# A four-layer graph network in one kernel: attention masks compared in the transposed layout, and another release, row loop and softplus in its state-space scan

## The chip, the cores and the metric

The kernel runs on one core of one Trainium2 chip. The metric is the time of one launch on the device, in microseconds (us). The engines are named as in the profile: PE (TensorE; PEld is its weight load), DVE (VectorE), ACT (ScalarE), POOL (GpSimd) and SP (SyncE, which here issues the DMA transfers).

## The reference, cut to what matters

`x` is 4096 x 128, `adj` 4096 x 4096 with entries 0 and 1. Four graph layers follow one another, each in a residual with a layer norm:

```python
x = _layernorm(x + _L0(x, h0, a, temp, adj))         # attention, two products with the softmax U
x = _layernorm(x + _L1(x, adj, weight, bias))        # d^-1/2 (adj + I) d^-1/2 @ (x @ weight) + bias
x = _layernorm(x + _L2(x, adj, gcn_w, gcn_b, ...))   # relu(adj @ x @ gcn_w + gcn_b), norm, state space
x = _layernorm(x + _L3(x, adj, W, B))                # weights from adj taken as distances
# in _L0
feat_1 = x @ a[:F]
feat_2 = x @ a[F:]
e = leaky_relu(feat_1 + feat_2.T, 0.2)
U = softmax(where(adj > 0, e, NEG_INF), axis=1)
prop_u = U @ x                                       # feat is made of x and prop_u
pu = U @ feat
# in _L2, 256 inner rows, 16 states, 4096 steps in time
dt = softplus(dbc[:, :8] @ w_dt + b_dt)
dA = exp(dt * A);  dBu = dt * B * u
hst = dAt * hst + dBut;  y_t = hst @ Ct
```

## The kernel before, in words

**Factorised softmax.** exp(leaky_relu(f1+f2)) is exp(f1)exp(f2) where f1+f2 > 0, and exp(0.2 f1)exp(0.2 f2) elsewhere. So the kernel needs two 0/1 masks of each row tile of 128 graph rows: `s1` = adj and (f1+f2 > 0), and `s2` = adj without s1. A product with a mask takes the mask's transpose as PE's weights: `s1T`, `s2T` and `mT` (all of adj) are fp8, 128 x 4096 for a tile, two of each in turn.

**Stages.** There are 32 row tiles. Stage A makes the masks and the first product with U, and stores `s1T` and `mT` to HBM. Stage B loads them again and makes the second product. Stage C (layer 1) and stage D (the graph part of layer 2) load `mT` and multiply. Stage M is the state-space part. A last path for general adjacency matrices runs only if `flag` says that an entry is neither 0 nor 1 or that the factors spread too far; with these inputs it doesn't run.

**Stage A** (DVE's step in block `vector`, PE's in `tensor`, ACT's in `scalar`, SP's in `sync`), per tile: SP loads 128 rows of adj into `adjt` (L876). PE transposes its upper halves as bf16 (L966, 4 groups of 8), and ACT copies each group to `mT` as fp8 (L1134). DVE counts entries that are neither 0 nor 1 (L1296, with a running sum in `cnt`), then compares f2, a row held on all partitions (`f2row`), with -f1, one scalar a partition, and multiplies by adj (L1298) into `s1r`. PE transposes `s1r` (L987), ACT copies it to `s1T` (L1142). DVE XORs `mT` and `s1T` to `s2T` (L1316, as 1024 words of four entries). PE multiplies with `s1T` (L977) and `s2T` (L994) one tile behind. Then come tails: ACT's `ta` (L1126), DVE's `sums` (L1327 to L1334), on every second tile DVE's `pair` (L1344 to L1357) which makes `feat` of two tiles, ACT's high parts of the next factors (L1147, L1148), and DVE's `low` parts (L1363).

```python
ch(v.scalar_tensor_tensor(out=s1r[:, par, :], in0=adjt[:, par, :], scalar=0.0, in1=adjt[:, par, :],
                          op0=ALU.is_gt, op1=ALU.not_equal, accum_out=cnt[:, bass.ds(it, 1)]))
v.scalar_tensor_tensor(out=s1r[:, par, :], in0=f2row[:, 0:N], scalar=nf1[:, bass.ds(it, 1)], in1=adjt[:, par, :],
                       op0=ALU.is_gt, op1=ALU.mult).then_inc(S["a_s1"], 1)
```

**Stages B, C, D.** In B, DVE XORs the masks of tile `it` (L1435), then takes the tail of the tile before (L1415 to L1400) and a low part (L1444, L1445); PE multiplies with `s1T` (L1012) and `s2T` (L1016). In C and D the product is L1049 and the tail begins with L1456 and L1474. D has the front of the first state-space chunk between its last tiles (tables `PE_D`, `ACT_D`, `DVE_D`).

**Stage M.** Four chunks of 1024 time steps; in a chunk 32 steps, one for each half of the 256 inner rows and each of the 16 states, 128x1024 each. In a step ACT makes the decay exp(dt A) in PSUM (L443), POOL `dBu` = dtu * B (L487, the B row on all partitions), DVE the scan `hh` (L525), then a copy of its last column to `state` (L516) and `hC` = hh * C (L519); PE adds up `hC` over the states (L373). The tables `PE_AHEAD`, `ACT_AHEAD` and `DVE_AHEAD` say after which step which part of the next chunk's front is taken: convolution taps (L332), projections, and the softplus, in which ACT makes exp(-|.|), 1+that (`w`) and its log, and DVE four operations of 128x2048 (L495, L499, L502, L504), the last of which is `dtu` = dt * u. SP broadcasts the B row (L302) and the C row (L305) of each step into a ring of four, in eight steps before and 24 in the loop's body, stores the next chunk's rows (L294), and sends a finished chunk's rows out (L313) after ACT has scaled them (L464). POOL's product waits for `hC` of the step before the last:

```python
g.wait_ge(S["m_h"], c * PER + (i + 1))
g.wait_ge(S["m_hC"], c * PER + (CR["m_hC"] + i - 2))
passed(g)
g.tensor_tensor(dBu[:, i % 2, :], half(dtu4, a, h), BC[:, i % NB, 0, :], ALU.mult).then_inc(S["m_dBu"], 1)
```

Of the kernel before, what the change touches and what calls it, by code (L numbers as in the profile page):

```python
# [85 lines left out]
def build(nc, A, out):  # L86
    ctx = ExitStack()
    with ctx:
# [201 lines left out]
        def mamba_sync(q, c0, part=None):  # L290
# [4 lines left out]
            def steps(c, a, lo, hi, more):  # L295
                if lo == 0:
                    q.wait_ge(S["m_bcS"], c * 16 + (CR["m_bcS"] + 16))
# [1220 lines left out]
```

## Time and profile before

| | |
|---|---|
| median of 3 runs | 1667.48 us (1666.23 to 1674.14) |
| profiled execution | 1678.3 us |
| its span in the trace | 1676.4 us |
| busy: PE, DVE, ACT, POOL | 1335.5, 1273.8, 723.9, 347.4 us |
| bytes moved by DMA | 310.76 MB |
| stages in the span: A, B, C, D, M | 51-522, 522-766, 766-910, 910-1086, 1086-1676 us |

A row of a timeline is: start, duration, engine, line, operation, out<-in by the names of the buffers, then the idle time of that engine before it and what ended that. Several tiles share a buffer, so the names are of buffers: the scan's result is shown as `y`, `hC` as `mT`, the B and C rows as `adjt`, `dBu` as `s2T`, `dtu` as `feat`, the tails of a tile as `tails`. A row of a group of instructions is: line, engine, operation, shape, count, then busy time and mean ns of one, then idle time of the engine just before them with what ended it.

### The profile page before, as it was taken

To read this page: it belongs to the slowest core of one execution; us is meant where nothing else is said; L and a number is where in the kernel's file an instruction comes from. 1 tells how busy PE (TensorE), PEld (TensorE's weight loads), DVE (VectorE), ACT (ScalarE), POOL (GpSimd) and SP (SyncE) were. 2 spreads that over 40 slices of the span, in tenths; PEclk is the share of its full clock that TensorE was granted. 3 is DMA by queue.
4 is the path that set the end of the run, shared out by engine and by line. 5 is a ranking of instruction groups with operands and counts; after the bars stand their busy time and mean duration, and the time that the engine had idled before them with its cause. 6 is when DMAs were issued, how large, how long until landed. Compare 5 with 4: busy or idle time off the path is not lost.

```text
span 1676.4 us, 29749 instructions
## 1 busy us (share of the span) xinstructions
PE 1335.5 (80%) x9426; PEld 955.3 (57%) x9426; DVE 1273.8 (76%) x2058; ACT 723.9 (43%) x1079; POOL 347.4 (21%) x202
## 2 busy tenths in 40 slices
PE   6288988888888999997998997789477766956454
PEld 5177777777776999996887776533133232313122
DVE  3799999999995666664554323699987996898795
ACT  3666756666662111111222255436434723652321
POOL 0000000000000000000000000165645663564562
PEclk8589999999998999998998999889878978987898
DMA  5156655555543434432332222577647864774772
GB/s 181 75 209 233 236 225 225 225 225 225 225 175 131 158 143 152 158 135 101 123 122 94 113 90 98 179 259 255 242 150 262 284 222 167 257 267 164 266 275 88
DMA packets 82397, 310.76 MB, mean 185 GB/s; under 512 B 10521, under 2 KB 19489, under 8 KB 78241
## 3 DMA queue, kind: packets, MB, share of 16 engines
q1 hardware_dynamic: 82338, 310.11, 51.4%
q8 instruction: 21, 0.34, 0.1%
q14 instruction: 38, 0.31, 0.1%
HBM read 273.88 MB, written 36.19 MB: 185 GB/s over the span
## 4 chain that ended last, share of the span: by engine, by line
PE 40%; DVE 24%; issue 23%; ACT 5%; POOL 3%; DMA 2%; DVEq 2%; SPq 0%; ACTq 0%; POOLq 0%
PE PS L1049 9%; PE PS L1012 7%; PE PS L1016 7%; DVE mT L519 4%; DVE y L525 4%; PE PS L994 3%; POOL s2T L487 3%; PE PS L373 3%; DVE s2T L1316 2%; PE PS L332 2%; ACT PS L443 1%; PE PS L381 1%; PE PS L987 1%; DVE s1r L1296 1%; PE PS L1032 1%
## 5 line engine op out<-in xcount | busy, mean ns | idle before, releaser
L373 PE MATMUL PS<-mT,idf 128*128 128x512 f32 x512 | 286.2, 697 | 165.4 <-DVE mT L519 165.4
L487 POOL TENSOR_TENSOR s2T<-feat,adjt 128x1024 f32<-128x1024 f32 x128 | 321.0, 2508 | 420.1 <-DMA adjt<-scratch_bc 212.4
L525 DVE TENSOR_TENSOR_SCAN y<-PS,state,s2T 128x1024 f32<-128x1024 f32 x128 | 299.1, 2338 | 40.8 <-POOL s2T L487 20.8
L373 PEld LDWEIGHTS PS<-mT,idf 128*128 128x128 f32 x512 | 102.1, 215 | 345.4 <-DVE mT L519 250.3
L443 ACT ACTIVATE PS<-y2b,Aneg 128x1024 f32 (+1 forms) x128 | 142.1, 1116 | 249.9 <-DVE y L525 224.8
L1049 PE MATMUL PS<-y,mT 128*128 128x256 f16 x2048 | 244.8, 281 | 4.1 <-DVE y L1445 2.0
L1049 PEld LDWEIGHTS PS<-y,mT 128*128 128x128 fp8e4 x2048 | 204.3, 101 | 35.3 <-issue 5.6
L519 DVE TENSOR_TENSOR mT<-y,adjt 128x1024 f32<-128x1024 f32 x128 | 177.2, 1385 | 19.5 <-PE PS L373 19.5
L1142 ACT ACTIVATE s1T<-PS 128x1024 fp8e4<-128x1024 bf16 x128 | 130.7, 1023 | 134.7 <-PE PS L987 134.7
L994 PE MATMUL PS<-y,s2T 128*128 128x262 f16 x1024 | 151.3, 295 | 8.8 <-DVE s2T L1316 8.7
L1296 DVE SCALAR_TENSOR_TENSOR s1r<-adjt 128x4096 bf16<-128x4096 f32 x32 | 141.6, 4424 | 9.1 <-DVE deg L1334 5.1
L977 PE MATMUL PS<-y,s1T 128*128 128x262 f16 x1024 | 139.3, 279 | 9.7 <-DVE y L1280 8.3
L1298 DVE SCALAR_TENSOR_TENSOR s1r<-f2row,nf,adjt 128x4096 bf16<-128x4096 f32 x32 | 143.5, 4484 | 3.8
L1134 ACT ACTIVATE mT<-PS 128x1024 fp8e4<-128x1024 bf16 x128 | 127.4, 1022 | 25.5 <-PE PS L966 25.3
L987 PE MATMUL PS<-idb,s1r 128*128 128x128 bf16 x1024 | 86.9, 234 | 56.4 <-DVE s1r L1298 56.0
L1012 PE MATMUL PS<-y1b,s1T 128*128 128x256 f16 x1024 | 119.6, 276 | 7.2 <-DVE y2b L1363 7.2
L994 PEld LDWEIGHTS PS<-y,s2T 128*128 128x128 fp8e4 x1024 | 101.0, 104 | 29.9 <-issue 12.2
L1016 PE MATMUL PS<-y2b,s2T 128*128 128x256 f16 x1024 | 117.0, 273 | 0.0
L1156 ACT ACTIVATE rstd<-mv,sc 128x1 f32<-128x1 f32 x96 | 28.3, 295 | 204.7 <-DVE mv L1397 204.7
L1012 PEld LDWEIGHTS PS<-y1b,s1T 128*128 128x128 fp8e4 x1024 | 101.4, 99 | 20.0 <-issue 7.5
L987 PEld LDWEIGHTS PS<-idb,s1r 128*128 128x128 bf16 x1024 | 74.4, 106 | 67.3 <-DVE s1r L1298 61.4
L977 PEld LDWEIGHTS PS<-y,s1T 128*128 128x128 fp8e4 x1024 | 95.4, 99 | 27.7 <-issue 12.3
(201 smaller groups left out, 1526.8 us busy)
## 6 DMA issues: line engine op xcount, KB each, us to landing
adjt<-scratch_bc SPq DMA_DIRECT2D x256, 512.0 KB, 4.5
adjt<-in_adj_dram SPq DMA_DIRECT2D x32, 2048.0 KB, 7.7
mT<-scratch_mT SPq DMA_DIRECT2D x96, 512.0 KB, 3.2
scratch_s1T<-s1T SPq DMA_DIRECT2D x32, 512.0 KB, 2.7
scratch_mT<-mT SPq DMA_DIRECT2D x32, 512.0 KB, 3.9
s1T<-scratch_s1T SPq DMA_DIRECT2D x32, 512.0 KB, 3.6
tails<-in_L_gnn_h_dram SPq DMA_DIRECT2D x32, 64.0 KB, 1.7
out_dram<-s1r SPq DMA_DIRECT2D x4, 512.0 KB, 3.8
```

The source lines that it names most:

```text
L373: ins = p.matmul(PS[:, sums_at(h) + b, :], idf[:], hC[i % NHC][:, b * BANK:(b + 1) * BANK], start=False, stop=(n == DS - 1))
L443: s.activation(decay(i), half(dt4, a, h), ACT.Exp, scale=Aneg[:, h, n:n + 1]).then_inc(S["m_dA"], 1)
L487: g.tensor_tensor(dBu[:, i % 2, :], half(dtu4, a, h), BC[:, i % NB, 0, :], ALU.mult).then_inc(S["m_dBu"], 1)
L519: v.tensor_tensor(hC[i % NHC], hh[:, i % 4, :], BC[:, i % NB, 1, :], ALU.mult).then_inc(S["m_hC"], 1)
L525: v.tensor_tensor_scan(hh[:, i % 4, :], decay(i), dBu[:, i % 2, :], state[:, i:i + 1], ALU.mult, ALU.add).then_inc(S["m_h"], 1)
L977: p.matmul(PS[:, 2 * op, 0:2 * COLS], s1T[:, op, j * P:(j + 1) * P], y1[:, j, :], start=(j == 0), stop=(j == NT - 1))
L987: ins = p.transpose(bank[:, k * P:(k + 1) * P], s1r[:, par, j * P:(j + 1) * P], idb[:])
L994: ins = p.matmul(PS[:, 2 * op + 1, 0:2 * COLS], s2T[:, op, j * P:(j + 1) * P], y2[:, j, :], start=(j == 0), stop=(j == NT - 1))
L1012: p.matmul(PS[:, 2 * par, 0:2 * D], s1T[:, par, j * P:(j + 1) * P], y1b[:, j, :], start=(j == 0), stop=(j == NT - 1))
L1016: ins = p.matmul(PS[:, 2 * par + 1, 0:2 * D], s2T[:, par, j * P:(j + 1) * P], y2b[:, j, :], start=(j == 0), stop=(j == NT - 1))
L1049: ins = p.matmul(PS[:, par, 0:2 * D], mT[:, par, j * P:(j + 1) * P], y[:, j, 0:2 * D], start=(j == 0), stop=(j == NT - 1))
L1296: ch(v.scalar_tensor_tensor(out=s1r[:, par, :], in0=adjt[:, par, :], scalar=0.0, in1=adjt[:, par, :], op0=ALU.is_gt, op1=ALU.not_equal, ac ...
```

## The change

**Stage A.** f1 and f2 come out of PE as two rows (two partitions) and go to HBM. SP broadcasts f1 in groups of 512 entries (four tiles) to `f1g`. In `compare`, DVE compares such a group with -f2 of a block of 128 columns: 32 operations of 128x512 for four tiles, f32 to fp8, eight in each tile's step, one group ahead. Their result already lies as `s1T` does, so s1T is the AND of it with `mT` (1024 words), and XOR gives `s2T` in the same step. The transposes of `s1r`, ACT's copies to `s1T` and the check are gone from A; all four PSUM banks 4 to 7 serve the transposes of adj, two groups of which stand ahead of the first product. SP loads the next adj after the transposes. The first high parts (`high`) and low parts (`firstlow`) are taken for all of y1 and then y2, and `firstlow` stands in DVE's first step.

**Stages B, C, D.** SP loads columns 0 to 2048 of adj again in B, 2048 to 3072 in C and 3072 to 4096 in D, and DVE checks them there, after the XOR in B and at the start of the step in C and D. The reduction of `cnt` over the partitions on POOL and `flag` move to the end of D. SP waits for the last check before it loads the first B and C rows.

**Stage M.** POOL's product waits for the copy of the state column instead of `hC`. SP has one row loop for a chunk, in which the B row is one step ahead of the C row. The chunk's output is sent from ACT's queue. In the softplus of a next chunk ACT adds Identity(1 - w), PE adds the four terms of dt in PSUM with the identity matrix as weights, ACT copies dt, and DVE multiplies each half by u out of PSUM (128x1024), the second half after the next chunk's first scan.

```diff
+                v.tensor_tensor(blocks(s1w, par), blocks(mw, par), overw[g][:, :, q * 32:(q + 1) * 32], ALU.bitwise_and).then_inc(S["a_s1"], 1)
...
+            def compare(g, part):
+                for b in range(8 * part, 8 * part + 8):
+                    ins = v.tensor_scalar(over[g][:, b, :], f1g[:, g, :], nf2[:, b:b + 1], None, ALU.is_gt, saturate=False)
+                ins.then_inc(S["a_c"], 1)
...
-                    ch(v.scalar_tensor_tensor(out=s1r[:, par, :], in0=adjt[:, par, :], scalar=0.0, in1=adjt[:, par, :],
-                                              op0=ALU.is_gt, op1=ALU.not_equal, accum_out=cnt[:, bass.ds(it, 1)]))
-                    v.scalar_tensor_tensor(out=s1r[:, par, :], in0=f2row[:, 0:N], scalar=nf1[:, bass.ds(it, 1)], in1=adjt[:, par, :],
-                                           op0=ALU.is_gt, op1=ALU.mult).then_inc(S["a_s1"], 1)
...
-                        s.activation(s1T[:, par, g * 1024:(g + 1) * 1024], PS[:, 6 + g % 2, :].bitcast(BF16), ACT.Copy, saturate=False).then_inc(S["a_s1E"], 1)
...
+            def check(st, it, par):
+                v.wait_ge(S[f"{st}_adj{par}"], (it - par) * 8 + 16)
+                lo, hi = CHECK[st]
+                a = adjt[:, par, 0:hi - lo]
+                v.scalar_tensor_tensor(out=a, in0=a, scalar=0.0, in1=a, op0=ALU.is_gt, op1=ALU.not_equal, accum_out=cnt[:, "bcd".index(st), bass.ds(it, 1)]).then_inc(S[st + "_chk"], 1)
...
                     masks(it, par, static)
+                    check("b", it, par)
...
-                    g.wait_ge(S["m_hC"], c * PER + (CR["m_hC"] + i - 2))
+                    g.wait_ge(S["m_st"], c * PER + (CR["m_st"] + i - 2))
...
+                row(0, 0)
+                for i in range(PER):
+                    if i + 1 < PER:
+                        row(0, i + 1)
+                    row(1, i)
...
+                    terms = (half(dt4, a, h), lnw[:, h, :], half(dtu4, a, h), ex[:, h, :])
+                    for b in range(TB):
+                        for n, term in enumerate(terms):
+                            ins = p.matmul(PS[:, FRONT + b, :], idf[:], term[:, b * BANK:(b + 1) * BANK], start=(n == 0), stop=(n == 3))
+                    ins.then_inc(S["m_dts"], 1)
...
+                    s.activation(half(dt4, a, h), front[h], ACT.Copy).then_inc(S["m_dtc"], 1)
...
+                        s.activation(w, w, ACT.Identity, bias=1.0, scale=-1.0).then_inc(S["m_sp"], 1)
...
+                    v.wait_ge(S["m_dtc"], c * NH + k + 1)
+                    v.tensor_tensor(half(dtu4, a, k), bank2(FRONT), half(u4, a, k), ALU.mult).then_inc(S["m_dtu"], 1)
...
+PE_AHEAD = {8: range(8), 10: range(8, 16), 12: range(16, 18), 14: range(18, 20), 16: range(20, 22), 18: [22], 20: [23], 26: [24], 28: [25]}
+ACT_AHEAD = {11: [0], 13: [1], 15: [2], 17: [3], 19: [4], 21: [5], 23: [6], 24: [7, 8], 25: [9, 10], 26: [11, 12], 29: [13], 31: [14]}
+DVE_AHEAD = {28: [0]}
```

The first place is DVE's loop body of stage A, an even tile, before; its `y1b` and `y2b` are the next factors, `tp`, `tails`, `deg` the sums. Before:

```order
L1296 SCALAR_TENSOR_TENSOR s1r,cnt<-adjt 128x4096
L70 REGISTER_ALU
L1298 REGISTER_ALU
L1298 SCALAR_TENSOR_TENSOR s1r<-f2row,nf,adjt 128x4096
L1313 REGISTER_ALU
L1315 REGISTER_ALU
L1316 TENSOR_TENSOR s2T<-mT,s1T 128x1024
```

And in the change, the same step of an even tile where it is written out:

```order
L1334 TENSOR_SCALAR s1r<-y2b,nf 128x512 x8
L1359 TENSOR_TENSOR s1T<-mT,f2row 128x1024
L1421 SCALAR_TENSOR_TENSOR y1b<-feat,Es,y1b 128x128
L1421 SCALAR_TENSOR_TENSOR y2b<-feat,Es,y2b 128x128
L1421 SCALAR_TENSOR_TENSOR y1b<-feat,Es,y1b 128x128
L1421 SCALAR_TENSOR_TENSOR y2b<-feat,Es,y2b 128x128
L1385 TENSOR_SCALAR tp<-ta,Ea 128x2
L1387 COPY tp<-PS 128x1
L1388 SCALAR_TENSOR_TENSOR tails<-PS,Eb,ta 128x262
L1390 SCALAR_TENSOR_TENSOR tp<-PS,Eb,tp 128x2
L1392 TENSOR_TENSOR deg<-PS,tp 128x1
L1368 TENSOR_TENSOR s2T<-mT,s1T 128x1024
```

Two operations over 4096 elements have become eight over 512 and one over 1024 words, and the XOR, which stood ahead of the low parts and the sums and belonged to the tile before, now stands behind them and belongs to this tile.

The second place is SP at the end of a chunk in stage M, where its loop's body ends (L272 before). Before:

```order
L302 DMA adjt<-scratch_bc 128x1024
L305 ISA
L305 DMA adjt<-scratch_bc 128x1024
L311 REGISTER_ALU
L313 ISA
L313 DMA out_dram<-s1r 128x8x128
L272 REGISTER_ALU
L272 COMPARE_AND_BRANCH
```

And in the change (L315 is both rows' line, L326 the loop's end):

```order
L312 REGISTER_ALU
L315 DMA adjt<-scratch_bc 128x1024 x2
L312 REGISTER_ALU
L315 DMA adjt<-scratch_bc 128x1024 x3
L326 REGISTER_ALU
L326 COMPARE_AND_BRANCH
```

The transfer to `out_dram` with its wait is gone from SP's queue; the last rows of a chunk are followed by the first of the next.

The third place is DVE in the last steps of a chunk in stage M. Before (two of its four operations of 128x2048, each between `hC` and the next scan, which is L525):

```order
L516 COPY state<-y 128x1
L519 TENSOR_TENSOR mT<-y,adjt 128x1024
L494 ISA
L495 REGISTER_ALU
L495 ISA
L495 SCALAR_TENSOR_TENSOR s1r<-feat,s1r 128x2048
L522 REGISTER_ALU
L525 SCALAR_TENSOR_TENSOR y<-PS,state,s2T 128x1024
L516 COPY state<-y 128x1
L519 TENSOR_TENSOR mT<-y,adjt 128x1024
L497 ISA
L499 TENSOR_TENSOR s1r<-s1r 128x2048
```

And in the change (L562 is `hC`, L568 the scan):

```order
L559 COPY state<-y 128x1
L562 TENSOR_TENSOR mT<-y,adjt 128x1024
L534 ISA
L535 REGISTER_ALU
L535 ISA
L535 TENSOR_TENSOR feat<-PS,y1b 128x1024
L565 REGISTER_ALU
L568 SCALAR_TENSOR_TENSOR y<-PS,state,s2T 128x1024
```

One product out of PSUM stands where the first of the four operations stood, behind a wait for ACT's copy of dt; the three others have no successor but the second product, which stands behind the next chunk's first scan.

## Rows read from the trace of the kernel before

**Rows 1.** Windows: stretch, length, busy time (count) of PE, PEld, DVE, ACT, POOL, then clock, DMA.
```profile
51.00:522.00 471.00, 383.61 (x4064) 327.96 (x4064) 434.00 (x608) 301.75 (x412) 0.00 (x0) 0.91 0.55 208
...
1086.00:1676.00 590.00, 397.01 (x838) 160.25 (x837) 515.06 (x480) 249.22 (x246) 316.34 (x126) 0.86 0.65 224
```

**Rows 2.** Timeline, stage A, DVE: start, duration, instruction, idle before and its releaser.
```profile
340.79 4.42 DVE L1296 SCALAR_TENSOR_TENSOR s1r<-adjt 128x4096 bf16<-128x4096 f32 x1 [0.31 <-issue]
...
349.76 1.22 DVE L1316 TENSOR_TENSOR s2T<-mT,s1T 128x1024 int32<-128x1024 int32 x1
...
350.89 0.34 DVE L1363 SCALAR_TENSOR_TENSOR y1b<-feat,Es,y1b  x1
...
351.94 0.22 DVE L1327 TENSOR_SCALAR tp<-ta,Ea 128x2 f32<-128x2 f32 x1
...
353.16 4.42 DVE L1296 SCALAR_TENSOR_TENSOR s1r<-adjt 128x4096 bf16<-128x4096 f32 x1 [0.35 <-DVE deg L1334]
...
364.29 0.16 DVE L1344 TENSOR_TENSOR tp<-tp 128x2 f32<-128x2 f32 x1 [0.16 <-DVE deg L1334]
...
368.36 4.42 DVE L1296 SCALAR_TENSOR_TENSOR s1r<-adjt 128x4096 bf16<-128x4096 f32 x1 [0.30 <-issue]
```

**Rows 3.** Timeline, stage A, ACT and PE.
```profile
341.19 0.39 ACT L1147 ACTIVATE y1b<-feat,Es  x1
...
342.72 2.84 ACT L1134 ACTIVATE mT<-PS 128x1024 fp8e4<-128x1024 bf16 x3
...
360.12 0.61 PE L966 MATMUL PS<-idb,adjt 128*128 128x128 bf16 x8
...
361.47 0.61 PE L966 MATMUL PS<-idb,adjt 128*128 128x128 bf16 x8
...
511.28 3.80 PE L994 MATMUL PS<-y,s2T 128*128 128x262 f16 x32
```

**Rows 4.** Groups of instructions, VectorE with one input: busy, mean ns, idle before.
```profile
L1476 DVE TENSOR_SCALAR tails<-tails 128x128 f32<-128x128 f32 x32 | 7.2, 226 | 1.1
...
L1356 DVE TENSOR_SCALAR tails<-tails 128x256 f32<-128x256 f32 x16 | 4.7, 295 | 0.5
...
L288 DVE TENSOR_SCALAR tails<-idf,dskip 128x128 f32<-128x128 f32 x2 | 0.4, 264 | 0.0
```

**Rows 5.** Groups of instructions, VectorE's first operation of a tile in B, D, C.
```profile
L1415 DVE SCALAR_TENSOR_TENSOR tails<-PS,g,ta 128x256 f32<-128x256 f32 x32 | 15.5, 483 | 29.7 <-ACT ta L1171 29.7
...
L1474 DVE SCALAR_TENSOR_TENSOR tails<-PS,sc,ta 128x128 f32<-128x128 f32 x32 | 11.2, 350 | 79.1 <-ACT ta L1206 79.0
...
L1456 DVE TENSOR_TENSOR tails<-ta,feat 128x128 f32<-128x128 f32 x32 | 9.3, 292 | 34.9 <-ACT ta L1188 34.9
```

**Rows 6.** Groups of instructions, state-space stage, VectorE: scan and C product.
```profile
L525 DVE TENSOR_TENSOR_SCAN y<-PS,state,s2T 128x1024 f32<-128x1024 f32 x128 | 299.1, 2338 | 40.8 <-POOL s2T L487 20.8 <-ACT PS L443 11.7 <-issue 8.2
...
L519 DVE TENSOR_TENSOR mT<-y,adjt 128x1024 f32<-128x1024 f32 x128 | 177.2, 1385 | 19.5 <-PE PS L373 19.5
```

**Rows 7.** Timeline, state-space stage, VectorE and POOL, two places in a chunk.
```profile
1269.25 2.34 POOL L487 TENSOR_TENSOR s2T<-feat,adjt 128x1024 f32<-128x1024 f32 x1 [1.55 <-DMA adjt<-scratch_bc]
...
1270.05 2.63 DVE L519 TENSOR_TENSOR mT<-y,adjt 128x1024 f32<-128x1024 f32 x1
...
1341.68 1.38 DVE L519 TENSOR_TENSOR mT<-y,adjt 128x1024 f32<-128x1024 f32 x1
...
1342.98 2.28 DVE L495 SCALAR_TENSOR_TENSOR s1r<-feat,s1r 128x2048 f32<-128x2048 f32 x1
...
1343.23 4.22 POOL L487 TENSOR_TENSOR s2T<-feat,adjt 128x1024 f32<-128x1024 f32 x1 [1.26 <-DVE mT L519]
```

**Rows 8.** Timeline and chain of waits, state-space stage, around a chunk's start.
```profile
1254.65 0.42 SPq L313 DMA_DIRECT2D out_dram<-s1r  x1
...
1265.14 2.35 DVE L525 TENSOR_TENSOR_SCAN y<-PS,state,s2T 128x1024 f32<-128x1024 f32 x1 [9.68 <-POOL s2T L487]
...
1279.38 6.89 PE PS L332 x16
```

More of the change, by code:

```diff
@@ L294, in ahead @@
                 q.dma_start(bcd[:, bass.ds(a * T, T)], dbcs[DTR:DTR + 2 * DS, :]).then_inc(S["m_bcS"], 16)
[L295 to L305 removed]
+            if part is not None:
+                return ahead(part, 0, 0)
@@ L306, in steps @@
                     if more and i == SYNC_AHEAD:
                         ahead(0, c + 1, a + 1)
-            def tail(c, a, more, early):
-                early()
-                if not c0:
-                    q.wait_ge(S["m_x3"], c + (CR["m_x3"] + 1))
-                    passed(q)
-                    q.dma_start(out.rearrange("(t p) d -> p t d", p=P)[:, bass.ds(a * TPC, TPC), :], zo).then_inc(S["m_out"], 16)
-            if part is not None:
-                return ahead(part, 0, 0)
-            chunks(q, ahead, 1, steps, tail, c0)
+            if c0:
+                ahead(0, c0, 0)
@@ L318, in mamba_pe @@
+            q.wait_ge(S["d_chk"], NT)
+            with q.Fori(0, NCH - 1) as a:
+                chunk(a + c0 if c0 else a, a, True)
+            chunk(c0 + NCH - 1, NCH - 1, False)
         def mamba_pe(p, c0, part=None):
@@ L385, in mamba_pe @@
                 return ahead(part, 0, 0)
-            chunks(p, ahead, 24, steps, tail, c0)
+            chunks(p, ahead, 26, steps, tail, c0)
         def mamba_scalar(s, ch, c0, part=None):
@@ L474, in mamba_scalar @@
                 s.wait_ge(S["d_xTe"], NT)
-            chunks(s, ahead, 13, steps, tail, c0)
+            chunks(s, ahead, 15, steps, tail, c0)
             ch.close(NCH)
@@ L562, in mamba_vector @@
                 return ahead(part, 0, 0)
-            chunks(v, ahead, 4, steps, tail, c0)
+            chunks(v, ahead, NH, steps, tail, c0)
             ct.close(NCH)
@@ L1365, in low @@
                 ins.then_inc(S["a_low"], 1)
-            tiles(v, step, lag=3)
-            ch.close(NT); ct.close(NT)
+            for it in range(8):
+                step(it, it, it)
+            with v.Fori(1, NT // 8 - 1) as i:
+                for k in range(8):
+                    step(i * 8 + k, k, None)
+            for it in range(NT - 8, NT + 3):
+                step(it, it % 8, it)
+            ct.close(NT)
             ct.begin()
-            ct(v.tensor_reduce(red[:, 0:1], cnt[:], AX_X, ALU.add))
             ct(v.tensor_reduce(red[:, 1:2], deg[:], AX_X, ALU.min))
@@ L1472, in stepD @@
                 ct.begin(it)
+                check("d", it, par)
                 v.wait_ge(S["d_ta"], it + 1)
```

297 lines of the change are left out of this document (168 added, 129 removed).

## The prediction, made before the changed kernel was run

> **What bounds the kernel now.** I read the stretches first: stage A (51 to 522 us) keeps DVE busy for 434.0 of 471.0 us, the state-space stage M (1086 to 1676 us) for 515.1 of 590.0 [rows 1]. Both wait on DVE; stages B, C and D, between them, I took from the idle time in front of DVE's first operation of a tile [rows 5]. Next the timeline of A: two tiles pass between the check that starts at 340.79 and the one at 368.36, so 27.57, or 13.79 us a tile, and DVE is hardly idle: check and threshold to 349.76 (8.97), XOR 1.13, the low parts of two tiles 1.05, the sums 1.2 (0.35 of it a gap), the same again without low parts, then the pair, 4.07 from 364.29 [rows 2]. ACT and PE wait in A [rows 3]. In M a step is scan 2.34, state copy, C product `hC` 1.385 on average [rows 6]; with nothing beside it the same shape costs 1.22 (the XOR, 128x1024 with two inputs) [rows 2]. So 0.165 a step is lost, and what runs beside it is POOL's product, 2.34 long, which starts 0.17 after `hC` has released it (1341.68+1.38 against 1343.23) and so ends when the next `hC` is under way [rows 7]. Every chunk also begins with a stall of nearly 10 us, 9.68 in the one shown [rows 8].
>
> **Stage A.** Removed per tile: check and threshold, 8.97. Moved, not removed: the check. Added: 8 compares 128x512, one AND, which costs what the XOR costs, 1.14. A compare is not in the trace. A one-input operation goes from 226 ns at 128 elements to 295 at 256, 0.54 ns an element [rows 4]; the two-input ones above go at (4.42-1.22)/3072 = 1.04 [rows 2]. At 0.54 a compare is 295+138 = 433 ns, plus 38 for a scalar read from a tile (264 against 226) [rows 4], 0.47 in all; consecutive operations start 0.09 before the former's end (349.76+1.22 against 350.89) [rows 2], so some 0.40 each, 3.2 a tile. If the new operation with its fp8 output ran at 1.04, it would be 0.25 more, 0.65, 5.2 a tile. I take 0.40, since its kind is that of the 226 and 295 rows. By the Trainium skill's "VectorE: DVE Perf Modes" (section on the TRN2 errata), such an operation takes 58 cycles plus half the elements, an estimate of 0.33 us; A would then be 7 us shorter, since only odd tiles end on DVE. The 295 at 256 elements speaks against it (the rule gives 194).
>
> An odd tile is then DVE's sum: 3.2 + 1.14 + sums 0.9 + XOR 1.14 + pair 3.8 (4.07 less the gap of 0.30 behind it) = 10.2. On an even tile the AND waits longer: ACT begins only after the pair, takes 1.5 to its first transpose copy (341.19 to 342.72) and then four copies, 2.84 for three [rows 3], 5.3 to 5.8 in all; behind it stand AND, low parts, sums and XOR, so 10.1 too. PE comes close: two groups of eight transposes cost 1.35 between 360.12 and 361.47 with eight matmuls among them, so 4 x 1.35 for the transposes with the first product, 3.80 for the second [rows 3]: 9.2, where the s1r transposes are gone. Per tile 13.79 - 10.2 = 3.59 for 24 tiles, 86. The last four have no compares and run at PE's 9.2: 18. The first four lose 4 x 8.97 and take 64 compares (25.6) and four ANDs: -6; firstlow and a shorter end, -5. **A: -115.** Bounds: -143 if PE sets the pace of all 28 tiles (28 x 4.59 = 128, and 15 at both ends); -75 with the slow compare, which adds 2 to every odd tile (24 in all) and 0.25 to each of the first 64 (16).
>
> **The check in B, C, D.** Priced from its own row: 4.42 for 4096, 1.04 ns an element less: 2.4 for 2048, 1.4 for 1024, its fixed part included. In B DVE is idle 29.7/32 = 0.93 us a tile [rows 5]. So 1.5 stays, x 32 = **+47**. In C, 1.4 against 34.9/32 = 1.09, **+9**. In D, 79.1/32 = 2.47 on average, which hides it in most tiles; near the end, where the first chunk's front fills DVE, it does not, and the front's softplus got two ACT operations: **+8**. Bounds for the three: +20 if DVE's other gaps hide half of it, +115 if nothing is hidden (32 x 5.2 us of checks is 166, less the idle that must remain).
>
> **Stage M.** (1) Release by the column copy. POOL is asked while `hC` has just begun, gets its inputs when `hC` ends, and is done about when the next scan is. Of 0.165 x 128 = 21 I take **-19**; both ends: 0, and -21. (2) The row loop. Now the output's transfer is issued at 1254.65 on SP, behind the wait for the normalised rows; the new chunk's B and C rows stand behind it, and the scan starts 9.68 us late [rows 8]. On ACT's queue that wait holds up no row. The scan's idle time behind POOL and "issue", 20.8 + 8.2 [rows 6], goes: **-29**. Late next is ACT, which issues a transfer (0.42, as SP's) per chunk behind its scaling. (3) Softplus. Four 128x2048 operations a chunk, 2.28 each with 0.08 less at the seam [rows 7], x 3 chunks in M = -26. In their place DVE takes two products 128x1024 out of PSUM, each 1.2, and the chain to the first of them is late: PE's 16 fp32 matmuls take about the 6.89 of the 16 at 1279.38 [rows 8], half of it before each product, and then ACT's copy; against steps of 3.4 that is 4.5 a chunk of waiting, the first product included, and 1.1 for the second. **-10**; -18 if the chain is hidden, +10 if each half stalls in full. (4) Added: POOL's all-reduce and the last check stand ahead of the first rows, +3; ACT's issues +2; PE bursts in front of the sums that `hC` waits for, +2. **M: -51**, bounds -65 and 0.
>
> **Sum.** -115 + 47 + 9 + 8 - 51 = -102. The profiled execution took 1678.3 (span 1676.4), so 1576; it lies 10.8 above the median of 1667.48, and that offset stays: **1565 us**.
>
> **Rivals.** *First, the compare at one element a cycle* (two-input speed). The fp8 output is a type that no one-input row of A has. Then A is at -75: 1605. Against it: both one-input rows of A's kind fit 0.54 an element. *Second, slower: POOL takes the pair first.* At 1269.25 POOL had begun 0.8 before `hC`, and `hC` took 2.63 instead of 1.22 [rows 7]: the later one waits. If the new release lets POOL start before `hC` in every step, each pays 1.4 more than the free 1.22, 1.24 more than now: +159 in place of -19, so 1565 + 178 = 1743. It costs more than the change brings from 102/1.4 = 73 of the 128 steps on. Against it: `hC` follows the copy on its own engine at once, while POOL starts 0.17 after its release. For it: `hC` may be held by the sums on PE. The Trainium skill's "SBUF — State Buffer" (section "Who interferes with whom") calls the pair of ports that DVE and GpSimd share an exclusive lock held for the whole instruction, whoever starts first. The trace agrees: `L495` first, and POOL's product took 4.22 instead of 2.34 [rows 7]. *Third, the checks hide in B* because DVE's tail there is a chain with gaps: 1565 - 45 = 1520. Against it: the chain's gaps lie inside the chain, and the check stands in front of it. *Fourth, M gives nothing*: the chunk's stall only changes what ends it (the first B row instead of SP's), or the new PE, ACT, DVE chain costs what the old operations did, or ACT's decay comes late: 1565 + 50 = 1615.
>
> **Chances and numbers.** Forecast with the terms as summed: 0.74; slow compare 0.10; POOL first 0.05; checks hidden 0.04; M without gain 0.07. The likeliest time is 1565. The range: downward the bounds of A (28 more) and of M and B (some 10 each, not all together): 1528; upward the slow compare, 1605, and the nearer part of the fourth rival: 1610. Outside lie POOL first, most of the hidden checks and a part of the fourth. About 0.5%, 8 us, is what a measurement of this kernel can tell from no change. Faster by more than that are all cases but the second rival: 0.93; within it 0.02 (POOL first in some 70 steps); slower 0.05.
>
> **What will show it.** In A: two tiles in 20 to 21 us; compare rows of 0.45 to 0.5 us (0.7 is the first rival), the AND ended by ACT's last copy on even tiles, and PE near 90% busy. In B: 8.8 us a tile, DVE without idle before its tail, PE waiting for the XOR. In M: `hC` at 1.22 to 1.25 on average, POOL's product at 3.5 rather than 2.5 (its wait for the pair is inside it); `hC` at 2.6 is the second rival. No idle time of 8 to 10 us in front of a chunk's scans; the L525 row's idle time behind POOL under 5. In the last steps of a chunk a wait of DVE for the copy of dt out of PSUM, 3 to 5 us long. The prediction is wrong if A saves less than 85, if B grows by less than 25 or more than 65, or if M's stretch is longer than 555 us.

## The result: 3.3% faster, outside the predicted range

The changed kernel takes 1615.46 us (1611.86 to 1621.24, 4 runs) against 1670.81 (1666.23 to 1675.29, 4 runs): a ratio of 0.9672, 95% interval 0.9629 to 0.9715. Forecast were 1565 and a range of 1528 to 1610. The sign was right; of the gain that was forecast, half came.

The stages can be cut at the same instructions in both traces. The view of one line gives count, least, median and greatest duration in ns, and the starts of the first and the last one. Of the kernel before (first products of B and of C, ACT's first tail operation in C and in D, the scan):

```profile
L1012 PE MATMUL PS<-y1b,s1T x1024: 272/273/422, 522.3 to 754.6; 128*128 128x256 f16 x171
...
L1049 PE MATMUL PS<-y,mT x2048: 269/273/422, 767.8 to 1077.8; 128*128 128x256 f16 x187
...
L1188 ACT ACTIVATE ta<-PS x32: 277/277/278, 774.1 to 903.5; 128x128 f32<-128x128 f32 x32
...
L1206 ACT ACTIVATE ta<-PS,sc x32: 357/367/368, 917.3 to 1078.1; 128x128 f32<-128x128 f32 x32
...
L525 DVE TENSOR_TENSOR_SCAN y<-PS,state,s2T x128: 2316/2336/2351, 1086.3 to 1649.2; 128x1024 f32<-128x1024 f32 x128
```

And of the changed kernel, the same five:

```profile
L1066 PE MATMUL PS<-y1b,s1T x1024: 269/273/421, 407.7 to 678.8; 128*128 128x256 f16 x171
...
L1103 PE MATMUL PS<-y,mT x2048: 269/273/421, 691.9 to 1042.6; 128*128 128x256 f16 x187
...
L1233 ACT ACTIVATE ta<-PS x32: 277/277/279, 698.0 to 847.2; 128x128 f32<-128x128 f32 x32
...
L1251 ACT ACTIVATE ta<-PS,sc x32: 355/367/369, 859.5 to 1042.9; 128x128 f32<-128x128 f32 x32
...
L568 DVE TENSOR_TENSOR_SCAN y<-PS,state,s2T x128: 2317/2342/2351, 1062.9 to 1586.0; 128x1024 f32<-128x1024 f32 x128
```

| stretch | before | after | difference | forecast |
|---|---|---|---|---|
| A: first check or compare (51.0, 51.5) to B's first product | 471.3 | 356.2 | -115.1 | -115 |
| B: to C's first product | 245.5 | 284.2 | +38.7 | +47 |
| C: to the first tail of D | 149.5 | 167.6 | +18.1 | +9 |
| D: first to last tail | 160.8 | 183.4 | +22.6 | +8 |
| last tail of D to the first scan | 8.2 | 20.0 | +11.8 | +3 |
| first scan to the end of the span (1676.4, 1613.4) | 590.1 | 550.5 | -39.6 | -54 |
| sum | | | -63.5 | -102 |

(The forecast's M, -51, stands here as +3 for its start and -54 for its steps.)

**Stage A** in the timeline of the changed kernel, two tiles from 235.20 to 255.28:

```profile
235.20 3.26 DVE L1334 TENSOR_SCALAR f2row<-y2b,nf 128x512 fp8e4<-128x512 f32 x8 [0.25 <-issue]
...
240.79 1.23 DVE L1359 TENSOR_TENSOR s1T<-mT,s1r 128x1024 int32<-128x1024 int32 x1 [2.33 <-ACT mT L1187]
...
245.14 3.25 DVE L1334 TENSOR_SCALAR f2row<-y2b,nf 128x512 fp8e4<-128x512 f32 x8
...
248.30 1.22 DVE L1359 TENSOR_TENSOR s1T<-mT,s1r 128x1024 int32<-128x1024 int32 x1
...
255.28 3.25 DVE L1334 TENSOR_SCALAR f2row<-y2b,nf 128x512 fp8e4<-128x512 f32 x8
```

Eight compares in 3.26 us (forecast 3.2), an AND that waits 2.33 for ACT's last copy on the even tile and not at all on the odd one, 20.1 us for two tiles where [rows 2] had 27.57. The last four tiles have no compares. Two of them still take 19.7:

```profile
361.85 1.23 DVE L1359 TENSOR_TENSOR s1T<-mT,f2row 128x1024 int32<-128x1024 int32 x1 [5.56 <-ACT mT L1187]
...
381.58 1.23 DVE L1359 TENSOR_TENSOR s1T<-mT,f2row 128x1024 int32<-128x1024 int32 x1 [5.56 <-ACT mT L1187]
```

DVE has 6.5 us less to do there and waits for ACT's copy instead. So by these rows the side of PE and ACT is almost as long as DVE's sum, and a cheaper compare would have brought only some 0.2 us a tile more (20.1 against 19.7 for two).

**Where the rest went**, in the groups of instructions (PE's product in C and D, `hC`, the check, DVE's first tail operation in B):

```profile
L1103 PE MATMUL PS<-y,mT 128*128 128x256 f16 x2048 | 247.4, 282 | 46.2 <-DMA mT<-scratch_mT 44.1 <-DVE y L1512 2.0
...
L562 DVE TENSOR_TENSOR mT<-y,adjt 128x1024 f32<-128x1024 f32 x128 | 174.2, 1362 | 17.0 <-PE PS L399 17.0
...
L1457 DVE SCALAR_TENSOR_TENSOR adjt<-adjt 128x1024 f32<-128x1024 f32 (+1 forms) x96 | 151.4, 1577 | 11.4 <-DVE xn L1466 6.3 <-issue 3.0
...
L1482 DVE SCALAR_TENSOR_TENSOR tails<-PS,g,ta 128x256 f32<-128x256 f32 x32 | 15.4, 480 | 0.0
```

PE now waits 44.1 us for loads of `mT` in C and D; before it was 2.0:

```profile
L1049 PE MATMUL PS<-y,mT 128*128 128x256 f16 x2048 | 244.8, 281 | 4.1 <-DVE y L1445 2.0 <-DMA mT<-scratch_mT 2.0
```

`hC` is at 1362 ns, hardly below the 1385 of [rows 6], and DVE no longer waits in front of B's tail (0.0, where [rows 5] has 29.7). The load of `mT` itself, in the view of DMA issues (KB, median us to landing), before and after:

```profile
mT<-scratch_mT SPq DMA_DIRECT2D x96, 512.0 KB, 3.2
```

```profile
mT<-scratch_mT SPq DMA_DIRECT2D x96, 512.0 KB, 5.0
```

In the timeline of stage C one sees why. SP issues the check's columns (L948) first, and that issue waits for a check; the load of `mT` (L979) follows 0.5 later, and PE has by then been waiting for the one before it:

```profile
774.28 0.33 SPq L948 DMA_DIRECT2D adjt<-in_adj_dram  x1
...
774.80 0.33 SPq L979 DMA_DIRECT2D mT<-scratch_mT  x1
...
775.66 3.65 PE L1103 MATMUL PS<-y,mT 128*128 128x256 f16 x32 [1.95 <-DMA mT<-scratch_mT]
```

Over the whole of C (691.9 to 859.5) SP's queue waits 127.4 us for checks, in the view of waits (sum, times, longest):

```profile
SPq L216 <- DVE adjt L1457: 127.4, 32, 9.3
```

**The start of the state-space stage.** POOL ends the reduction at 1047.1, and its first product begins 13.34 later, behind nothing that the profile names; the scan waits 15.38 for it:

```profile
1046.71 0.39 POOL L1134 PARTITION_ALL_REDUCE stat<-red  x1 [195.70 <-DVE red L1561]
...
1060.44 4.63 POOL L526 TENSOR_TENSOR s2T<-feat,adjt 128x1024 f32<-128x1024 f32 x2 [13.34 <-issue]
...
1062.86 4.65 DVE L568 TENSOR_TENSOR_SCAN y<-PS,state,s2T 128x1024 f32<-128x1024 f32 x2 [15.38 <-POOL s2T L526]
```

In between, POOL's queue shows only this, with nothing else until 1060.44:

```profile
L526 POOLq MODIFY_POOL_CONFIG  x2: 11/11/11, 1047.9 to 1047.9; - x2
```

That is a change of POOL's configuration, 12.5 us ahead of the product. The same pair stands in B, in front of POOL's first operation there, in the trace of before and in that of the changed kernel (timeline, with the row of the configuration from the view of its line):

```profile
523.18 0.37 POOL L1070 PARTITION_ALL_REDUCE stat<-red  x1 [482.96 <-DVE red L1375]
...
536.61 0.34 DVE L1400 TENSOR_SCALAR xn<-tails,mv,rstd 128x128 f32<-128x128 f32 x1
...
L1076 POOLq MODIFY_POOL_CONFIG  x2: 11/11/11, 537.2 to 537.2; - x2
...
544.67 1.60 POOL L1076 TENSOR_TENSOR xs<-xn,b1row 128x128 f32<-128x128 f32 x2 [21.12 <-issue]
```

```profile
421.88 0.35 DVE L1466 TENSOR_SCALAR xn<-tails,mv,rstd 128x128 f32<-128x128 f32 x1
...
L1127 POOLq MODIFY_POOL_CONFIG  x2: 11/11/11, 422.5 to 422.5; - x2
...
430.15 0.44 POOL L1127 TENSOR_TENSOR xs<-xn,b1row 128x128 f32<-128x128 f32 x1 [389.47 <-issue]
```

Most of the 21.12 us before is no gap of POOL: its operand `xn` is there only at 536.95. From the change of configuration on it is 7.5 us before and 7.6 in the changed kernel, there after 389 us without work on POOL. Nothing waits for POOL at either place.

**The steps.** Two of the places where POOL's product (L526) stands ahead of `hC` (L562):

```profile
1088.57 3.06 POOL L526 TENSOR_TENSOR s2T<-feat,adjt 128x1024 f32<-128x1024 f32 x1 [0.37 <-DVE state L559]
...
1089.41 3.30 DVE L562 TENSOR_TENSOR mT<-y,adjt 128x1024 f32<-128x1024 f32 x1
...
1113.05 2.36 POOL L526 TENSOR_TENSOR s2T<-feat,adjt 128x1024 f32<-128x1024 f32 x1 [0.38 <-DVE state L559]
...
1113.76 2.74 DVE L562 TENSOR_TENSOR mT<-y,adjt 128x1024 f32<-128x1024 f32 x1 [0.98 <-PE PS L399]
```

Plain steps have `hC` at 1.21, as forecast, and a step takes 3.44. But at 1089.41 one `hC` directly follows another, POOL had been waiting since 1088.57, and gets the pair when the first `hC` ends: 3.30. At 1113.76 `hC` had waited for sums on PE, and POOL had begun at 1113.05: 2.74. Over all 128 the longest is 3.31, and some three in a chunk are above 2.7.

One more operation of DVE pays, the small product `nb` of the norm, in each chunk but the last. Before, and in the changed kernel behind a product of POOL that began at 1221.05:

```profile
1250.54 0.17 DVE L553 SCALAR_TENSOR_TENSOR nb<-mv,rstd 128x8 f32<-128x8 f32 x1
```

```profile
1221.05 2.97 POOL L526 TENSOR_TENSOR s2T<-feat,adjt 128x1024 f32<-128x1024 f32 x1 [0.47 <-DVE state L559]
...
1221.96 2.09 DVE L596 SCALAR_TENSOR_TENSOR nb<-mv,rstd 128x8 f32<-128x8 f32 x1
```

The 39.6 us that the steps gained can be added up from the groups of instructions. The first scan's own wait is left out: 3.6 us for ACT before, 15.4 after.

| DVE, from the first scan on | before | after | difference |
|---|---|---|---|
| scan's idle time | 37.2 | 12.6 | -24.6 |
| softplus: four operations of 128x2048; two products and their waits (4.5) | 27.2 | 11.8 | -15.4 |
| `hC` and its waits | 196.7 | 191.2 | -5.5 |
| `nb` | 0.7 | 6.4 | +5.7 |
| sum | | | -39.8 |

Of the softplus, one of the four operations before and the two products after (window from the first scan on):

```profile
L502 DVE TENSOR_TENSOR y2b<-y2b,s1r 128x2048 f32 x3 | 6.8, 2277 | 0.0
```

```profile
L535 DVE TENSOR_TENSOR feat<-PS,y1b 128x1024 f32 x6 | 7.3, 1209 | 4.5 <-ACT y2b L449 4.5
```

PE's granted clock in these steps rose from 0.86 to 0.94. What that is worth was not tried apart; DVE's waits for PE in front of `hC` fell by 2.5 (19.5 to 17.0).

### The profile page after: what moved, and what is told of

The parts are those of the page before. It is cut to its first block and busy times, and to the rows that moved or that the text cites. A ratio compares the mean times of both kernels' runs of the same rounds, so it can differ in the third digit from the quotient of the medians.

```text
span 1613.4 us, 27792 instructions
## 1 busy us (share of the span) xinstructions
PE 1267.9 (79%) x8498; PEld 893.1 (55%) x8498; DVE 1252.6 (78%) x2435; ACT 609.7 (38%) x965; POOL 409.1 (25%) x202
## 5 line engine op out<-in xcount | busy, mean ns | idle before, releaser
L526 POOL TENSOR_TENSOR s2T<-feat,adjt 128x1024 f32<-128x1024 f32 x128 | 381.3, 2980 | 156.5 <-DVE state L559 117.2
L399 PE MATMUL PS<-mT,idf 128*128 128x512 f32 x512 | 254.2, 630 | 125.9 <-DVE mT L562 125.9
L568 DVE TENSOR_TENSOR_SCAN y<-PS,state,s2T 128x1024 f32<-128x1024 f32 x128 | 299.2, 2340 | 28.0 <-POOL s2T L526 15.4
L1103 PE MATMUL PS<-y,mT 128*128 128x256 f16 x2048 | 247.4, 282 | 46.2 <-DMA mT<-scratch_mT 44.1
L399 PEld LDWEIGHTS PS<-mT,idf 128*128 128x128 f32 x512 | 93.8, 196 | 281.7 <-DVE mT L562 196.3
L562 DVE TENSOR_TENSOR mT<-y,adjt 128x1024 f32<-128x1024 f32 x128 | 174.2, 1362 | 17.0 <-PE PS L399 17.0
L1040 PE MATMUL PS<-y,s1T 128*128 128x262 f16 x1024 | 135.4, 280 | 52.3 <-DVEq L1393 25.6
L1127 POOL TENSOR_TENSOR xs<-xn,b1row 128x128 f32 (+1 forms) x32 | 14.5, 453 | 632.7 <-issue 389.5
L1457 DVE SCALAR_TENSOR_TENSOR adjt<-adjt 128x1024 f32<-128x1024 f32 (+1 forms) x96 | 151.4, 1577 | 11.4 <-DVE xn L1466 6.3
L1049 PE MATMUL PS<-y,s2T 128*128 128x262 f16 x1024 | 123.5, 277 | 2.7 <-DVE y L1324 2.7
L1070 PEld LDWEIGHTS PS<-y2b,s2T 128*128 128x128 fp8e4 x1024 | 100.2, 98 | 11.6
L1026 PE MATMUL PS<-idb,adjt 128*128 128x128 bf16 x1024 | 76.1, 225 | 4.8 <-ACT mT L1187 4.8
L1026 PEld LDWEIGHTS PS<-idb,adjt 128*128 128x128 bf16 x1024 | 68.3, 101 | 8.7 <-issue 5.2
```

What stands on the lines that cost most here:

```text
L399: ins = p.matmul(PS[:, sums_at(h) + b, :], idf[:], hC[i % NHC][:, b * BANK:(b + 1) * BANK], start=False, stop=(n == DS - 1))
L562: v.tensor_tensor(hC[i % NHC], hh[:, i % 4, :], BC[:, i % NB, 1, :], ALU.mult).then_inc(S["m_hC"], 1)
L568: v.tensor_tensor_scan(hh[:, i % 4, :], decay(i), dBu[:, i % 2, :], state[:, i:i + 1], ALU.mult, ALU.add).then_inc(S["m_h"], 1)
L1026: ins = p.transpose(bank[:, k * P:(k + 1) * P], tops[:, par, j * P:(j + 1) * P], idb[:])
L1040: p.matmul(PS[:, 2 * op, 0:2 * COLS], s1T[:, op, j * P:(j + 1) * P], y1[:, j, :], start=(j == 0), stop=(j == NT - 1))
L1049: ins = p.matmul(PS[:, 2 * op + 1, 0:2 * COLS], s2T[:, op, j * P:(j + 1) * P], y2[:, j, :], start=(j == 0), stop=(j == NT - 1))
```

## The experiments

Each of e1 to e5 and e7 is the changed kernel with one edit; e8 has three of them together, e9 builds on e8, and e10 and e11 on e9. The stages by the cuts above, in us:

| kernel | B starts | B | C | D | to first scan | scan to end | median of runs |
|---|---|---|---|---|---|---|---|
| changed | 407.7 | 284.2 | 167.6 | 183.4 | 20.0 | 550.5 | 1615.5 |
| e1_mt_first | 403.9 | 283.4 | 157.3 | 170.6 | 21.0 | 555.7 | 1594.5 |
| e2_reduce_late | 408.6 | 283.2 | 167.5 | 182.3 | 7.3 | 553.8 | 1601.1 |
| e3_hc_release | 406.5 | 284.1 | 167.0 | 181.7 | 20.2 | 552.6 | 1612.5 |
| e4_hc_first | 404.6 | 283.3 | 167.4 | 185.8 | 19.9 | 542.3 | 1606.4 |
| e5_out_on_sp | 405.0 | 283.5 | 170.6 | 185.6 | 19.5 | 567.0 | 1624.4 |
| e7_no_checks | 406.9 | 244.1 | 148.4 | 164.2 | 13.9 | 554.2 | 1531.9 |
| e8_three | 404.9 | 283.7 | 157.4 | 170.9 | 7.7 | 545.1 | 1572.2 |
| e9_check_in_a | 425.6 | 255.5 | 159.6 | 170.8 | 7.4 | 543.8 | 1565.5 |
| e10_two_places | 428.6 | 254.9 | 159.7 | 171.3 | 7.1 | 544.2 | 1565.0 |
| e11_hc_and_a | 424.2 | 255.0 | 159.7 | 171.5 | 7.3 | 554.5 | 1573.8 |

Against the kernel before, the ratios and intervals are 0.9555 (0.9525 to 0.9586) for e1, 0.9588 (0.9557 to 0.9619) for e2, 0.9654 (0.9622 to 0.9686) for e3, 0.9628 (0.9600 to 0.9657) for e4 and 0.9714 (0.9676 to 0.9751) for e5; e3 and e4 overlap with the changed kernel's own, so of these two the stages speak. A stage is read from one execution: the steps of the changed kernel, e1, e2 and e7, which have the same instructions, lie between 550.5 and 555.7.

**The order of two loads (e1).**

```diff
-                    entries(st, it, par, static)
                     if static == 0:
                         q.wait_ge(S[prev + "_prod"], NT)
...
                     q.dma_start(mT[:, par, :].bitcast(U8), stM[bass.ds(it, 1)]...
+                    entries(st, it, par, static)
```

> In stages C and D each tile's load of mT is issued ahead of the load of the check's columns instead of behind it and behind its wait for a check; nothing else. Theory 1 (the mT load is late because it queues behind the check's load and shares the transfer engines with it; PE waited 44.1 us for it): C goes from 167.6 us (first product of C to first tail of D) to about 152 and D from 183.4 to about 165, so about 1580 to 1590 us in all. Rival (DVE's own check sets the tile: 1.2 us more on a chain that was 4.2 long): C and D stay within 5 us, DVE waits for the check's columns instead, 1610 to 1620 us.

C lost 10.3 us and D 12.8, and PE's wait for `mT` went from 44.1 to 3.0:

```profile
L1103 PE MATMUL PS<-y,mT 128*128 128x256 f16 x2048 | 244.6, 280 | 5.3 <-DMA mT<-scratch_mT 3.0 <-DVE y L1512 2.0
```

Theory 1 holds, with some 5 us less in each stage than expected. SP's wait for checks in C fell from 127.4 to 24.7 us, while the load itself still takes 4.4 (median), so what PE had waited for was the late issue more than a slow transfer. What stays, 7.8 in C and 9.8 in D against the kernel before, is near the price of the check that was forecast (9 and 8); some 3 of D's are there without any check (e7).

**The reduction behind the scan (e2).**

```diff
-            g.wait_ge(S["s_red"], 3)
-            g.partition_all_reduce(stat[:], red[:], P, RMAX).then_inc(S["s_red"], 1)
             mamba_gpsimd(g, 0)
+            g.wait_ge(S["s_red"], 3)
+            g.partition_all_reduce(stat[:], red[:], P, RMAX).then_inc(S["s_red"], 1)
...
```

DVE's two operations that make `flag` of it move behind the stage as well.

> POOL's reduction over the partitions and the flag move from the start of the state-space stage to behind it; the wait for the last check stays ahead of the first B rows. Theory 2 (POOL needs some 13 us between the reduction and its first product, the 13.34 'issue' in the changed kernel's trace, as 21.12 stood behind the reduction in the kernel before): the first scan starts about 8 us after the last tile of D instead of 20, some 12 us less, about 1603 us. Rival (the first scan is late because the first B rows are loaded only after the last check): the start stays 16 to 20 us behind D, 1610 to 1620 us.

The first scan starts 7.3 us behind D's last tail, 0.9 sooner than in the kernel before, and POOL's product now waits for its row alone:

```profile
1041.63 0.37 ACT L1251 ACTIVATE ta<-PS,sc 128x128 f32<-128x128 f32 x1 [0.84 <-PE PS L1103]
...
1046.45 4.65 POOL L526 TENSOR_TENSOR s2T<-feat,adjt 128x1024 f32<-128x1024 f32 x2 [196.58 <-DMA adjt<-scratch_bc]
...
1048.89 4.65 DVE L568 TENSOR_TENSOR_SCAN y<-PS,state,s2T 128x1024 f32<-128x1024 f32 x2 [3.62 <-POOL s2T L526]
```

So without the reduction in front the wait for the last check costs nothing, and the 12.7 us came with the reduction on POOL. The Trainium skill's "GPSIMD Engine Reference" (section 2.1, Instruction dispatch) says that the first call of a freshly loaded piece of POOL code pays a load of some 6 us that no instruction shows. The rows agree with the kind, a change of POOL's configuration and then nothing; by their measure it is 7.5 to 7.6 in B of both kernels and 12.5 in front of the first scan. That it is a load of code no run shows.

**Who releases POOL (e3, e4, e11).**

```diff
-                    g.wait_ge(S["m_st"], c * PER + (CR["m_st"] + i - 2))
+                    g.wait_ge(S["m_hC"], c * PER + (CR["m_hC"] + i - 2))
```

> POOL's product waits for hC again, as in the kernel before; all else as changed. Theory 3 (the column copy saves 0.165 us in each of about 110 plain steps, 18 us, but lets POOL take the pair ahead of three hC a chunk, 2.1 + 1.5 + 1.6 us each, 19 us): hC back at 1.38 to 1.40 on average without the cases of 2.7 to 3.3 us, plain steps 3.6 instead of 3.44, total within 6 us of the changed kernel, 1609 to 1622. Rival (the release is worth what was forecast, and the missing time lies elsewhere): 15 to 20 us slower, 1630 to 1636.

Back to the old release, the steps take 552.6 instead of 550.5, a difference within the 5 us by which equal steps differ: as the change stands, the column copy is worth nothing that these runs can tell, and not 19. In e4 the copy stays, and POOL is held where it would overtake:

```diff
+                    if i in (1, EARLY + 1):
+                        g.wait_ge(S["m_hC"], c * PER + (CR["m_hC"] + i - 1))
+                    else:
                         g.wait_ge(S["m_st"], c * PER + (CR["m_st"] + i - 2))
+                    if not isinstance(c, int) or c * PER + i > 2:
+                        g.wait_ge(S["m_y"], c * PER + (i - 2))
```

> POOL's product keeps the release by the column copy, but waits also for the sums on PE that the hC beside it waits for, and at the two places of a chunk where two hC follow one another it waits for the second of them. Theory 3: no hC above 2 us, hC at 1.22 to 1.25 on average, state-space stage 12 to 19 us shorter, about 1598 to 1604 us. Rival (the blocked hC are hidden, since the scan behind them waits for ACT's decay or for POOL anyway): hC falls to 1.25 but the total stays within 4 us of the changed kernel's 1615.

In the groups, the scan and `hC`:

```profile
L573 DVE TENSOR_TENSOR_SCAN y<-PS,state,s2T 128x1024 f32<-128x1024 f32 x128 | 299.2, 2340 | 37.9 <-POOL s2T L531 20.1 <-ACT PS L476 17.8
...
L567 DVE TENSOR_TENSOR mT<-y,adjt 128x1024 f32<-128x1024 f32 x128 | 155.9, 1219 | 16.5 <-PE PS L399 16.5
```

And the changed kernel's scan:

```profile
L568 DVE TENSOR_TENSOR_SCAN y<-PS,state,s2T 128x1024 f32<-128x1024 f32 x128 | 299.2, 2340 | 28.0 <-POOL s2T L526 15.4 <-ACT PS L476 12.6
```

`hC` falls from 174.2 to 155.9 us in all, the whole 18.3 that theory 3 asked for. But the scans wait 9.9 more for POOL and ACT (37.9 against 28.0), so the steps gain 8.2, and all four runs (1605.3 to 1607.9) lie below those of the changed kernel (from 1611.9). Expectation and rival each got half: less than the 12 to 19, more than 4. `nb` is not held back by this edit and still takes 2.08.

**The output's queue (e5).** The transfer goes back to SP, after the eighth pair of rows of the next chunk.

```diff
                 for i in range(PER):
+                    if i == EARLY and not c0 and not first:
+                        send(c - 1, a - 1)
...
```

> The finished chunk's output is sent from SP again, after the eighth row pair of the next chunk as in the kernel before, instead of from ACT; the row loop stays one loop. Theory (the wait for the normalised rows on SP held up the rows of every new chunk: three stalls of 8 to 10 us): the scan's idle time behind POOL or 'issue' comes back with 24 to 29 us, total 1638 to 1645. Rival (the loop without a break removed the stall, wherever the output is sent from): within 6 us of 1615.

The steps took 16.5 us more, the runs 9: the profiled execution (1633.1) was the longest of four with a median of 1624.4. The stall is there again, with the mechanism as forecast: SP sends at 1229.21, the rows come behind it, POOL waits 11.05 for its row and the scan 6.46 (5.02 and 5.20 in the two other chunks):

```profile
1229.21 0.42 SPq L310 DMA_DIRECT2D out_dram<-s1r  x1
...
1236.26 2.34 POOL L531 TENSOR_TENSOR s2T<-feat,adjt 128x1024 f32<-128x1024 f32 x1 [11.05 <-DMA adjt<-scratch_bc]
...
1238.63 2.35 DVE L573 TENSOR_TENSOR_SCAN y<-PS,state,s2T 128x1024 f32<-128x1024 f32 x1 [6.46 <-POOL s2T L531]
```

That is 17 of the 29 us of [rows 6]; for the rest, the order of the rows in the one loop was not tried apart. The number expected was too large, the rival's 6 too small.

**Without the checks (e7).** `entries` and `check` return at once, the waits for the last check are gone.

> Left out: the check of adj's entries and the loads for it, in B, C and D, and the wait for the last check. The output doesn't need them with these inputs. Theory: they cost what B, C and D grew by, 39 + 18 + 23, and little at the start of the state-space stage, where POOL's reduction still stands: B 245, C 150, D 161 us, total 1533 to 1540. Rival (part of the growth in C and D is not the checks, but the softplus in D's front and other shifts): C and D together above 320, total above 1545.

83.5 us less: the moved check costs twice what the scan's steps gained. B, C and D are within 4 us of the kernel before, so nothing else in the change lengthened them by more than some 3 us, in D; that this is the front's softplus with its two more ACT operations was not tried apart. The start of the state-space stage shrank too, by 6.1 us, which was not expected. The reduction stands in front here as well, but the first product comes 7.62 us behind it instead of 13.34:

```profile
975.08 4.63 POOL L525 TENSOR_TENSOR s2T<-feat,adjt 128x1024 f32<-128x1024 f32 x2 [7.62 <-issue]
```

Here the rows' transfers are over before POOL's configuration changes at 967.4 (busy share of the DMA engines 0.01 until 975.0); in the changed kernel they are issued only behind the last check and run until 1056 (0.63 from 1047.9 to 1060.4). In B of the changed kernel the share was 0.77 and the gap 7.6 all the same, so why it is 5 us longer in front of the first scan stays open.

**A second trace of the kernel before (e6_before_again).**

> The kernel before once more, for a second trace. The profiled execution lay 10.8 us above the median of the runs. Theory (what it lost is PE's time in the state-space stage, where its granted clock was 0.84 to 0.87 and hC waits for sums on PE): here that stage is 8 to 12 us shorter at a higher clock, the others within 2 us. Rival (lost all over): every stage shorter by about 0.6%.

It took 1674.7 us at a granted clock of 0.906, and every stage lies within 3 us of the first trace. Neither expectation was met, since this execution was a long one too: the runs of before spread over 1666 to 1677 us, with clocks of 0.920 down to 0.903. The changed kernel's profiled execution (1615.3) lies on its median. Of the 21 runs of before that stand beside the experiments, the eight up to 1668.4 us have clocks of 0.917 to 0.919, and all but one of the longer ones 0.903 to 0.912. Where the 10 us go inside an execution stays open, since no short one has a trace.

**Together (e8), and a better place for the check (e9, e10, e11).**

> The three edits together: mT loaded ahead of the check's columns in C and D, POOL's reduction behind the state-space stage, and POOL's product held behind the hC it would overtake. If they lie in different stages and add up: 21 + 14 + 9 = 44 less than 1615, 1568 to 1575. If the earlier start of the state-space stage only meets the wait for the last check (a later one now, since the check's columns load second): 1580 to 1587.

1572.2 us, ratio 0.9411 (0.9380 to 0.9442): the three add up. e9 is e8 with half of B's check moved between the compares and the AND of stage A, with another buffer for its output (SP's waits for it are not shown):

```diff
+                    a = adjt[:, par, CHECK["a"][0]:CHECK["a"][1]]
+                    v.scalar_tensor_tensor(out=junk, in0=a, scalar=0.0, in1=a, op0=ALU.is_gt, op1=ALU.not_equal, accum_out=cnt[:, 0, bass.ds(it, 1)]).then_inc(S["a_chk"], 1)
                     v.wait_ge(S["a_adjE"], 4 * (it + 1))
...
```

> The three edits, and half of B's check (1024 of its 2048 columns) moves into stage A, between the compares and the AND, where DVE waits 51 us in all for ACT's copies, on rows of adj that are there anyway. If the check fits into that wait: A longer by 2 to 8 us, B shorter by 34 (32 x 1.07), total 1540 to 1548. If it pushes the AND and so the tile (odd tiles wait only 1.1 us): A longer by 15 to 35, total 1555 to 1575.

A grew by 20.7 and B shrank by 28.2: the second case; the AND of an odd tile has no wait that could hide it (at 248.30 above). Still 1565.5 us, ratio 0.9363 (0.9342 to 0.9385).

> As e9_check_in_a, but POOL's product is held only at the two places of a chunk where two hC follow one another, and no longer for the sums on PE. If the wait for the sums costs more than the hC it protects (it made the scan wait 5 us more for POOL): 3 to 6 us faster than e9_check_in_a. If it pays: 3 to 6 us slower.

1565.0, ratio 0.9355 (0.9335 to 0.9376), no difference: the hold for the sums neither pays nor costs.

> As e9_check_in_a, but POOL's product waits for hC everywhere, as in the kernel before. Theory 3 (the column copy is worth its 0.165 us a step once no hC is overtaken): 10 to 18 us slower than e9_check_in_a. Rival (what the release gives to hC is taken back by scans that wait for POOL or ACT): within 5 us.

8.4 slower, 10.7 in the steps: held back at the two places, the release by the copy is worth some 10 us. Of the versions that keep the check e9 and e10 are the fastest, faster than both kernels.

## Why the prediction was wrong

The forecast lay 50 us too low: 39 in the sum of the stages, 11 in the offset. The 39 are 9 in C, 15 in D, 9 at the start of M and 14 in its steps, less 8 in B.

- **Stage A, -115: right**, in its size and in its parts (0.48 a compare against 0.47, 20.1 for two tiles against 20.4). The first rival, the slow compare, is out. The last four tiles, priced at PE's 9.2, took 9.9; so the bound with all tiles at 9.2 was out of reach.
- **B, +47: right, a little large** (+38.7). DVE sets the tile, 8.88 us; 8.8 stood among the signs, while the term itself gives 7.67 + 1.47 = 9.1; of the check, 1.21 a tile stayed beyond DVE's idle time (8.88 against 7.67) and not 1.5.
- **C and D, +9 and +8: the step that failed** is "In C, 1.4 against 34.9/32": it counted the moved check on DVE alone. Its load stands on SP's queue too, ahead of `mT`, behind a wait for a check. That cost 10 and 13 us (e1); the check itself costs about what was forecast.
- **The start of M, +3: failed.** The term named POOL's all-reduce and gave it no price from a row. The rows were there: POOL's change of configuration at 537.2 and its first product at 544.67, 7.5 us later. That gap had been hidden, and was now moved in front of the scan, where it is 12.5 (e2: 12.7 in all; e7: 7.6 of gap). Why it is longer there stays open.
- **Column-copy release, -19: failed**, nothing that e3 can tell from noise. Plain `hC` fell to 1.21 as forecast, but ten of the 128 took 2.7 to 3.3 and three `nb` 2.1. The second rival's mechanism was right in kind and its condition was named ("`hC` may be held by the sums on PE"), but not counted. Two other cases, two `hC` in a row at the cuts of the step loop and `nb`, were not seen; they stand in DVE's order of instructions. The Trainium skill's "SBUF — State Buffer" (section "Who interferes with whom") says that the order of issue decides who blocks. The trace agrees: `hC` took 3.30 behind a product that had been asked 0.84 before.
- **The chunk's stall, -29: right.** The scan's idle time behind POOL and "issue", 29.0, is gone but for the start; e5 brings 17 of it back. Against it, the scan's waits for ACT rose by 4.5 (8.1 to 12.6), the late decay that the fourth rival named; ACT's sending is not the reason, for with the output back on SP they are 12.4 (e5).
- **Softplus, -10: right in sign, too small** (-15.4). DVE waits 1.5 a chunk for the copy of dt, 2.7 with the first product, where 4.5 was forecast.
- **The offset, "that offset stays": failed.** The profiled execution of before was at the upper end of a spread of 11 us, and the changed kernel's is at its median. Stage times compare with stage times; 1565 should have been 1576 by the prediction's own sum.

## What to carry to other kernels

A moved step is priced on every queue that it enters: the DVE time of these checks was forecast well, and their loads, issued ahead of a load that PE needs, cost as much again in C and D until the order was turned. An operation that has been hidden, such as POOL's reduction, keeps the gap that follows it when it is moved into the open, so look for that gap where it is hidden now, and count it only from where the next operation's operands are there. And where two engines take turns on something, releasing one earlier helps only where the other can't be late or twice in a row.
